# Mamba block and ternary FFN on one core: order of out_proj, GELU halves, their rounding, and GpSimd's remainder

**Profiler page.** One profiled execution on the slowest core, in us unless ns is written; L12 is line 12 of the kernel. 1 busy time (PEld: TensorE's weight loads), 2 busy tenths in 40 slices (PEclk: granted clock), 3 DMA queues, 4 the chain that ended last, 5 costly groups with the idle time before them and its releaser, 6 DMA issues.

```text
span 1958.1 us, 30115 instructions
## 1 busy us (share of the span) xinstructions
PE 1469.4 (75%) x9080; PEld 1282.1 (65%) x9080; DVE 1318.2 (67%) x1962; ACT 1242.6 (63%) x2622; POOL 1182.5 (60%) x1503
## 2 busy tenths in 40 slices
PE   4666678877777877877777878887787877876864
PEld 2222567767776777776776777776776777775764
DVE  2678876867668676867668676877668676866310
ACT  4454576767576676667577676758577676766443
POOL 1634657666657567676657667676667657666322
PEclk8787888888888888888788988888888987887977
DMA  3222100101001010101001010101001010000000
GB/s 109 97 81 70 33 23 18 41 23 35 20 23 40 18 37 23 40 18 40 19 18 41 23 36 24 34 24 34 25 18 40 24 35 24 29 23 29 2 7 6
DMA packets 38934, 63.76 MB, mean 33 GB/s; under 512 B 5216, under 2 KB 19424, under 8 KB 38640
## 3 DMA queue, kind: packets, MB, share of 16 engines
q10 hardware_dynamic: 18944, 33.83, 5.8%
q1 hardware_dynamic: 19696, 26.02, 4.1%
HBM read 55.38 MB, written 4.46 MB: 31 GB/s over the span
## 4 chain that ended last, share of the span: by engine, by line
PE 30%; POOL 28%; issue 17%; ACT 12%; DVE 10%; POOLq 1%; ACTq 1%; DVEq 0%; DMA 0%; SPq 0%
POOL S L468 16%; PE fP L612 8%; PE fP L613 7%; POOL Glo L539 5%; PE sT L636 5%; DVE S L1118 4%; PE hP L600 3%; PE fP L600 3%; ACT dA L865 2%; DVE acc L1132 2%; PE fP L733 2%; PE fP L734 2%; POOL S L471 1%; POOL x L549 1%; ACT Rw L1028 1%
## 5 line engine op out<-in xcount | busy, mean ns | idle before, releaser
L468 POOL TENSOR_TENSOR S<-X,Bs 128x1024 f32<-128x1024 f32 x256 | 610.0, 2383 | 374.6 <-PE sT L636 271.2
L1118 DVE TENSOR_TENSOR_SCAN S<-dA,S 128x512 f32<-128x512 f32 x512 | 621.3, 1214 | 172.9 <-ACT dA L865 106.9
L865 ACT ACTIVATE dA<-delta,A 128x255 f32<-128x255 f32 x1024 | 446.8, 470 | 423.9 <-DVE S L1118 261.2
L612 PE MATMUL fP<-Ghi,w_h 128*128 128x256 f32 x2048 | 567.0, 312 | 117.8 <-POOL Glo L539 80.1
L613 PE MATMUL fP<-Glo,w_h 128*128 128x256 f32 x2048 | 539.2, 298 | 0.0
L612 PEld LDWEIGHTS fP<-Ghi,w_h 128*128 128x128 f32 x2048 | 427.5, 209 | 138.0 <-POOL Glo L539 72.6
L1132 DVE SCALAR_TENSOR_TENSOR acc<-sT,CT,acc 128x512 f32<-128x512 f32 x480 | 350.4, 733 | 202.3 <-PE sT L636 201.6
L636 PE MATMUL sT<-ident,S 128*128 128x128 f32 x2048 | 354.6, 306 | 117.9 <-DVE acc L1132 101.7
L613 PEld LDWEIGHTS fP<-Glo,w_h 128*128 128x128 f32 x2048 | 427.7, 209 | 0.0
L636 PEld LDWEIGHTS sT<-ident,S 128*128 128x128 f32 x2048 | 269.6, 157 | 190.1 <-DVE acc L1132 103.3
L539 POOL TENSOR_TENSOR Glo<-Rw,Ghi 128x1024 fp32r<-128x1024 f32 x96 | 225.8, 2354 | 194.4 <-ACT Ghi L1035 179.9
(11 more groups left out here) (137 smaller groups left out, 2036.2 us busy)
## 6 DMA issues: line engine op xcount, KB each, us to landing
Bs<-b_rows ACTq DMA_DIRECT2D x128, 256.0 KB, 3.1
Rw<-in_h SPq DMA_DIRECT2D x11, 512.0 KB, 3.2
xh<-in_x SPq DMA_DIRECT2D x16, 256.0 KB, 2.8
xt<-in_x SPq DMA_DIRECT2D x16, 256.0 KB, 2.9
out<-x SPq DMA_DIRECT2D x16, 256.0 KB, 2.2
x<-in_h SPq DMA_DIRECT2D x5, 512.0 KB, 3.2
Rw<-in_w SPq DMA_DIRECT2D x4, 512.0 KB, 4.6
w_in<-in_in_proj SPq DMA_DIRECT2D x1, 1024.0 KB, 5.7
```

Source lines behind the costliest of these rows:

```text
L468: pool.tensor_tensor(s[:, :, :], X[par][:, :, :], row[:, None, :].broadcast_to([P, DT, T]), ALU.mult).then_inc(scan_pool.sem, 1)
L612: pe.matmul(dst, w[:, i, cols_], hi[:, i, :], start=(j == 0), stop=False)
L865: a = act.activation(dA[half][:, i, 1:], delta[par][:, d, 1:], ACT.Exp, scale=A[:, d * N + n:d * N + n + 1])
L1118: a = dve.tensor_tensor_scan(pair, dA[half][:, :, :].rearrange("p d t -> p (d t)"), pair, 0.0, ALU.mult, ALU.add)
```

**Old kernel.**

| | before |
|---|---|
| median of 3 runs (lowest to highest) | 1962.97 us (1961.39 to 1963.79) |
| the profiled execution's own time / its span | 1959.91 / 1958.1 us |
| mean granted TensorE clock | 0.842 |
| busy: PE / DVE / ACT / POOL | 1469.4 / 1318.2 / 1242.6 / 1182.5 us |
| chain that ended last, by engine | PE 30%, POOL 28%, issue 17%, ACT 12%, DVE 10% |

**Task.**

```python
# Mamba block, on layernorm(x); d_inner 512, 16 states
h = x * rsqrt(mean(x * x) + EPS) * norm_w
u, z = split(h @ in_proj_w.T, 2)
uc = silu(conv_b + causal_conv(u, conv_w))
dt, Bm, Cm = split(uc @ x_proj_w.T, [dt_rank, dt_rank + N])
dt = softplus(dt @ dt_proj_w.T + dt_proj_b)
hcur = exp(dt * A) * hprev + dt * Bm * uc        # scan over the tokens, for each state
y = (einsum('bdn,bn->bd', hcur, C_t) + uc * D) * silu(z)
attn = y @ out_proj_w.T + x
# around both: x = x + layernorm(block(layernorm(x)))
# FFN
h = silu(tlin(x, w1_w, w1_s)) * tlin(x, w2_w, w2_s)       # 1024 wide
h = gelu(tlin(h, h1_w, h1_s))                              # 1024 x 1024
h = gelu(tlin(h, h2_w, h2_s))                              # 1024 x 1024
ffn = tlin(h, w3_w, w3_s)                                  # back to 256
```

**Change tried.**

- The product with `w_out` moves one half step ahead (hs 4 to 3) and, on TensorE, in front of the first block of the second hidden layer. Its PSUM bank in `USES` moves in front of `h2_0`, so that `h2_1` now waits for `out`'s reader (`o_add`). The steps of ScalarE, VectorE and GpSimd that serve it (`o_base`, `o_add` and statistics, its layernorm, `o_norm`) move one half step ahead too.
- In both hidden layers ScalarE applies GELU to the low half and rounds that half around the scaling of the last block (block 7): GELU low, scale block 7, round low, GELU high, table load. Before, all blocks were scaled, both GELUs run, the table loaded, and the low half was rounded one half step later.
- At hs 1 and 13 GpSimd forms the second remainder (`Glo`, high half) ahead of X*B of the state due there; before it came behind it.

```diff
@@ -189,9 +189,10 @@
         carry_act = Steps(sem("carry_act"), [f"h{n}" for n in range(N)])
         tail_act = Steps(sem("tail_act"),
                          ["o_base", "o_norm", "xf", "xf_hi"] + [f"a{m}" for m in range(HM)]
-                         + ["silu1", "silu0", "hi0_1", "hi0_0"] + [f"h1_{m}" for m in range(HM)]
-                         + ["gelu1_0", "gelu1_1", "hi1_0", "hi1_1"])
-        end_act = Steps(sem("end_act"), [f"h2_{m}" for m in range(HM)] + ["gelu2_0", "gelu2_1", "hi2_0", "hi2_1", "w3", "norm"])
+                         + ["silu1", "silu0", "hi0_1", "hi0_0"] + [f"h1_{m}" for m in range(HM - 1)]
+                         + ["gelu1_0", f"h1_{HM - 1}", "hi1_0", "gelu1_1", "hi1_1"])
+        end_act = Steps(sem("end_act"), [f"h2_{m}" for m in range(HM - 1)]
+                        + ["gelu2_0", f"h2_{HM - 1}", "hi2_0", "gelu2_1", "hi2_1", "w3", "norm"])
         head_pe = Steps(sem("head_pe"), ["hT", "z0", "z1", "u0", "u1", "xp", "cT", "d0", "d1"])
         turn_pe = Steps(sem("turn_pe"), [f"t{t}_{n}" for n in range(N) for t in range(TT)])
         tail_pe = Steps(sem("tail_pe"),
@@ -281,7 +282,7 @@
                     return c - 1, m
 
 
-        USES = (["yT0", "yT1", "h2_0", "h2_1", "out"] + [f"h2_{m}" for m in range(2, HM)] + ["xfT", "w3"] + [f"a{i}" for i in range(HM // 2)]
+        USES = (["yT0", "yT1", "out"] + [f"h2_{m}" for m in range(HM)] + ["xfT", "w3"] + [f"a{i}" for i in range(HM // 2)]
                 + [f"b{i}" for i in B_ORDER] + [f"h1_{m}" for m in range(HM)])
 
         def ring(par, use):
@@ -539,8 +540,8 @@
                 return pool.tensor_tensor(Glo[:, rows, :], Rw[:, rows, :], Ghi[:, rows, :].bitcast(F32), ALU.subtract)
 
             def tail_step(f, fp, hs):
-                if hs in (6, 8):
-                    s, row = ("o", 0) if hs == 6 else ("x", 6)
+                if hs in (5, 8):
+                    s, row = ("o", 0) if hs == 5 else ("x", 6)
                     pool.wait_ge(tail_vec.sem, tail_vec.at(f, f"{s}_aggr"))
                     normal(tail_ln, f, f"{s}_", tmv, tsm, row)
                 if hs == 7:
@@ -575,9 +576,11 @@
                     n = hs // 2
                     if scan and hs == 9:
                         carry_in(c, 1, False if seq_start is None else seq_start)
+                    if end and hs in (1, 13):
+                        end_step(c - 2, par, hs)
                     if scan and hs % 2 == 1 and n + 2 < N:
                         front(c, par, n + 2)
-                    if end:
+                    if end and hs not in (1, 13):
                         end_step(c - 2, par, hs)
                     if tail:
                         tail_step(c - 1, 1 - par, hs)
@@ -753,7 +756,7 @@
                                 mm = pe.transpose(ring(1 - fp, f"yT{i}")[:, d, t * P:(t + 1) * P],
                                                   acc[:, t, (2 * i + d) * P:(2 * i + d + 1) * P], ident[:, :])
                         mm.then_inc(tail_pe.sem, 1)
-                if hs == 4:
+                if hs == 3:
                     pe.wait_ge(tail_vec.sem, tail_vec.at(f, "yz1"))
                     steps, chunk, name = last_reader(f + 1, "out")
                     pe.wait_ge(steps.sem, steps.at(chunk, name))
@@ -809,9 +812,11 @@
                         turn(c, par, n - 1, hs % 2)
                     if tail and n == 0:
                         turn(c - 1, 1 - par, N - 1, hs % 2)
+                    if tail and hs == 3:
+                        tail_step(c - 1, 1 - par, hs)
                     if end:
                         end_step(c - 2, par, hs, tail)
-                    if tail:
+                    if tail and hs != 3:
                         tail_step(c - 1, 1 - par, hs)
                     if head:
                         head_step(c + 1, 1 - par, hs)
@@ -978,11 +983,11 @@
                 act.preload_act_table_set(LN_EXP)
 
             def tail_step(f, fp, hs):
-                if hs == 3:
+                if hs == 2:
                     act.wait_ge(xt_in.sem, xt_in.at(f, "landed"))
                     act.wait_ge(end_pool.sem, end_pool.at(f - 2, "sum"))
                     normed(o, xt, mr[fp], 0).then_inc(tail_act.sem, 1)
-                if hs == 7:
+                if hs == 6:
                     act.wait_ge(tail_ln.sem, tail_ln.at(f, "o_nmr"))
                     normed(o, o, tsm, 0).then_inc(tail_act.sem, 1)
                 if hs == 10:
@@ -1009,24 +1014,29 @@
                     act.wait_ge(tail_vec.sem, tail_vec.at(f, f"b{(half + 1) * HM // 2 - 1}"))
                     act.copy(Ghi[:, rows, :], Rw[:, rows, :]).then_inc(tail_act.sem, 1)
                 if 25 <= hs < 32:
-                    for m in ((hs - 25,) if hs < 31 else (HM - 2, HM - 1)):
-                        if m == 0:
-
-                            act.wait_ge(tail_pool.sem, tail_pool.at(f, "lo0_0"))
-                        act.wait_ge(tail_pe.sem, tail_pe.at(f, f"h1_{m}"))
-                        act.activation(Rw[:, m, :], ring(1 - fp, f"h1_{m}")[:, 0, :], ACT.Copy,
-                                       scale=c_("h1_s", m)).then_inc(tail_act.sem, 1)
+                    m = hs - 25
+                    if m == 0:
+
+                        act.wait_ge(tail_pool.sem, tail_pool.at(f, "lo0_0"))
+                    scaled(f, tail_act, tail_pe, f"h1_{m}", m, ring(1 - fp, f"h1_{m}"), c_("h1_s", m))
                 if hs == 31:
-                    gelu(f, tail_act, f"h1_{HM - 1}", tail_pe)
-
-            def gelu(c, steps, done, products):
-
-                act.wait_ge(products.sem, products.at(c, done))
+                    m = HM - 1
+                    gelu(f, tail_act, f"h1_{HM // 2 - 1}", 0)
+                    scaled(f, tail_act, tail_pe, f"h1_{m}", m, ring(1 - fp, f"h1_{m}"), c_("h1_s", m))
+                    round_half(f, tail_act, "gelu1_0", 0)
+                    gelu(f, tail_act, f"h1_{m}", 1)
+                    act.preload_act_table_set(LN_EXP)
+
+            def scaled(c, steps, products, name, m, bank, scale):
+
+                act.wait_ge(products.sem, products.at(c, name))
+                act.activation(Rw[:, m, :], bank[:, 0, :], ACT.Copy, scale=scale).then_inc(steps.sem, 1)
+
+            def gelu(c, steps, done, half):
+
+                rows = slice(half * HM // 2, (half + 1) * HM // 2)
                 act.wait_ge(steps.sem, steps.at(c, done))
-                low, high = slice(0, HM // 2), slice(HM // 2, HM)
-                act.activation(Rw[:, low, :], Rw[:, low, :], ACT.Gelu).then_inc(steps.sem, 1)
-                act.activation(Rw[:, high, :], Rw[:, high, :], ACT.Gelu).then_inc(steps.sem, 1)
-                act.preload_act_table_set(LN_EXP)
+                act.activation(Rw[:, rows, :], Rw[:, rows, :], ACT.Gelu).then_inc(steps.sem, 1)
 
             def round_half(c, steps, done, half):
 
@@ -1035,20 +1045,22 @@
                 act.copy(Ghi[:, rows, :], Rw[:, rows, :]).then_inc(steps.sem, 1)
 
             def end_step(g, gp, hs):
-                if hs in (0, 1):
-                    round_half(g, tail_act, f"gelu1_{hs}", hs)
-                if hs in (12, 13):
-                    round_half(g, end_act, f"gelu2_{hs - 12}", hs - 12)
+                if hs == 0:
+                    round_half(g, tail_act, "gelu1_1", 1)
+                if hs == 12:
+                    round_half(g, end_act, "gelu2_1", 1)
                 if 4 <= hs < 12:
                     m = hs - 4
                     if m == 0:
 
                         act.wait_ge(end_pool.sem, end_pool.at(g, "lo1_1"))
-                    act.wait_ge(end_pe.sem, end_pe.at(g, f"h2_{m}"))
-                    act.activation(Rw[:, m, :], ring(gp, f"h2_{m}")[:, 0, :], ACT.Copy,
-                                   scale=c_("h2_s", m)).then_inc(end_act.sem, 1)
+                    if m == HM - 1:
+                        gelu(g, end_act, f"h2_{HM // 2 - 1}", 0)
+                    scaled(g, end_act, end_pe, f"h2_{m}", m, ring(gp, f"h2_{m}"), c_("h2_s", m))
                 if hs == 11:
-                    gelu(g, end_act, f"h2_{HM - 1}", end_pe)
+                    round_half(g, end_act, "gelu2_0", 0)
+                    gelu(g, end_act, f"h2_{HM - 1}", 1)
+                    act.preload_act_table_set(LN_EXP)
                 if hs == 15:
                     act.wait_ge(end_pe.sem, end_pe.at(g, "w3"))
                     act.copy(o[:, :, :], ring(gp, "w3")[:, :, :]).then_inc(end_act.sem, 1)
@@ -1199,7 +1211,7 @@
                         dve.wait_ge(tail_vec.sem, tail_vec.at(f, f"y_d{i}"))
                         dve.tensor_tensor(z[fp][:, 2 * i:2 * i + 2, :], ring(1 - fp, f"yT{i}")[:, :, :],
                                           z[fp][:, 2 * i:2 * i + 2, :], ALU.mult).then_inc(tail_vec.sem, 1)
-                if hs == 6:
+                if hs == 5:
                     dve.wait_ge(tail_act.sem, tail_act.at(f, "o_base"))
                     dve.wait_ge(tail_pe.sem, tail_pe.at(f, "out"))
```

**Outcome.** The kernel now needs 3.9% less time.

The changed kernel takes 1886.03 us (median of 4 runs, 1884.17 to 1891.26) against 1962.33 us for the one before. The ratio is 0.9612 (95% interval 0.9591 to 0.9634): 76 us less, 3.9%.

What follows compares the result with a forecast made beforehand. No engine bounds it alone: in each pass of about 110 us the two GELUs leave TensorE waiting. 1.2 + 0.9 = 2.1 us over some 14 passes, about 29 us, less other waits: 24 us, so 1939 us, between 1918 and 1966.

Steps and rivals of the forecast that it cites:

- what the last product's wait is worth: Second GELU: last product no longer held by the second remainder, about 1.9 us a pass, net 0.9 after z's delay.
- The loss at z: Second GELU: the 1.03 us cast moves ahead of the table load and z's copy, 1.0 us lost a pass.
- The term of the first stage: Start of a pass, out_proj's order and first GELU: the transpose ahead of 1083.00 comes about 1.2 us earlier.
- The count: Whole kernel: 2.1 us a pass over some 14 full passes, about 29 us, less some for other waits.
- the deduction: Whole kernel: other waits (B loads, decays) take back some of about 29 us, leaving 24 us.
- The rival in the prediction: Out_proj all at slow clock (7.5 us), block 1 waits, z's delay stays: 1 us lost a pass, 1978 us; slower 0.17.

**Why the gain was three times the forecast.**

**The main cause.** The last FFN product stood still in its middle until GpSimd had formed the second half's remainder. Over ten passes of the old kernel that remainder was ready 3.0 us after the product's start; with the change it is ready 0.6 us ahead of it. ScalarE rounds the low half before its table load, so GpSimd can form the first remainder earlier (it starts 7.0 us ahead of the product in place of 4.5), and GpSimd forms the second one ahead of X*B instead of behind it. The product went from 6.89 us to 4.03 in a pass. With this wait alone taken out of the old kernel and no instruction moved (the product then reads the low half's remainder a second time and leaves out the high half's), the time fell from about 1965 to 1917.6 us. With the second GELU's part alone (all of the change that serves the second hidden layer) it fell to 1912.2, and with all but that part only to 1953.1. So 47 to 51 of the 76 us are this wait and what hangs on it, taken out first; taken out last, with all but the second GELU's part changed, the same wait is worth 68 us (1953.1 to 1885.3).

**The step that failed: what the last product's wait is worth.** The prediction gave it 1.9 us a pass, less 1.0 us for the later copy of z, net 0.9. Alone, the second GELU's part gave 3.4 us a pass (110.6 to 107.2). Three things were missed.

- The idle time was about right in the mean of ten passes (1.85 us; 1.43 in the pass that was read), but the clock behind it was put at nothing. The one pass that was read had its 24 matmuls after the wait at the full clock. In the next pass the matmul went from 0.28 to 0.42 us (granted 0.62 in that stretch), and passes of the two kinds alternate: 5.5 to 6.3 and 7.7 to 8.0 us for the product. The mean saved is 6.89 - 4.03 = 2.86 us, so about 1.0 us of it is the slower clock. No run separates the two.
- The loss at z was 0.65 us rather than 1.0 in the mean, and by the product's start only 0.14 us of it was left (57.19 to 57.33). The granted clock from 48 to 52 us of the pass was 0.94 there in place of 0.84.
- What waits for the product's end gained more than the end itself. The end came 2.72 us earlier with the part alone (2.86 less 0.14), and the pass became 3.37 us shorter. The next X*B on GpSimd waits for TensorE's transposes behind the product or for a ScalarE copy that stands behind the copy of the product's result; it begins 0.7 to 0.8 us after the product's end in both kernels (at 64.8 and 62.1 us of the pass). ScalarE's wait at the copy of the result fell from 74.1 to 30.1 us in the whole kernel. Where the last 0.65 us are won was not tried apart.

The Trainium skill's page "TensorE: Matmul & The Clock Gate" says, under "HAM oscillation — how this bites in real kernels", that in a loop which waits for data (there a DMA) between bursts of matmuls the array falls back to its slow clock, and the next burst starts cold. One trace agrees: with all of the second GELU put back, a wait of 3.48 us was followed at once by matmuls of 0.41 to 0.42 us in place of 0.28. In the old kernel the fall came only 1.1 us after the matmuls had resumed.

**The term of the first stage.** The prediction credited out_proj's order and the first GELU together with 1.2 us a pass. X*B of state 4 did come 1.6 us earlier, and the details were near: out_proj took 5.7 us in the pass shown (about 6 forecast), and block 1 of the second hidden layer waited 1.4 us for `o_add` (about 1.5 forecast). But with the rest of the change in place the whole credit belongs to the first GELU's part. With out_proj put back the kernel took 1884.6 us against 1886.0, and X*B of state 4 came 1.95 us earlier than before, not 1.6. With out_proj in front, TensorE waits for z, runs most of it at the lower clock (granted 0.62 over the product in the pass shown), and has another slow stretch later in the second layer (granted 0.71 from 36 to 40 us of a pass, against 1.00 with out_proj put back). It then holds a better clock from 48 to 52 us (0.98 against 0.74), and the last product ends at the same place (59.7 and 59.8 us). Why that second slow stretch appears was not tried apart.

**The parts do not add.** The first GELU's part was worth 28 us on top of the second GELU's part (1912.2 to 1884.6), and 26 us with out_proj's move as well (1886.0). With the second GELU as before, it and the move together gave only 10 us (1963.4 to 1953.1): the last product began 2.3 us earlier in the pass and ended where it had, at 64.1 us, after a wait of 3.49 us in place of 1.85 in the mean. Taking that wait out of the same kernel brought it to 1885.3. A sum of separate terms cannot show this; a wait that ends last decides what an earlier stage is worth. Neither the first GELU's part nor out_proj's move was run alone.

**The count.** The prediction took 14 passes and deducted 5 us for other waits. The count was near; what the deduction stood for was not traced. From the first pass's X*B of state 0 to the last pass's, the change saves 60 us of the profiled span (1660.2 to 1600.4); in the ten passes that were averaged it is 4.43 us a pass. The other 16 of the 76 us are saved from there to the end, in the last pass and the work behind its scan (241 us before, 225 after), for which the prediction had no term.

**The rival in the prediction** (1978 us: the slow clock lasts through all of out_proj, 7.5 us, and block 1 waits at that clock) did not come true: out_proj took 5.7 us, and the blocks behind it ran at the full clock (granted 1.00). What the move did cost was no more than it gave.

**GpSimd's order** was half of the effect: with it alone put back, at both hidden layers, the kernel took 1926.0 us, 40 of the 76 us more than with the whole change.

**What to carry to other kernels.**

Where a product stops in its middle for one half of its input, price the wait together with the clock behind it and with what waits for the product's end; here 1.9 us of idle time were worth 3.4 us a pass. Read several passes before a row is taken as typical: here about every second one was 2 us worse than the one that was read. Before an earlier stage is given a gain, find the next wait that would swallow it.

**What was not expected of the hardware.**

A wait of only 2.05 us inside the last product was followed by a fall to the lower clock, 1.1 us after matmuls had resumed (0.28 to 0.42 us each), while a wait of 1.43 us in the pass before was not. The length of the wait alone does not tell which: in the same trace one of 1.95 us was not followed by a fall, and with GpSimd's order put back waits of 1.90 us were followed by either. The 16 out_proj matmuls of a pass had a mean of 389 ns behind two blocks of products, and of 542 ns directly behind an idle stretch, 4.97 us long in the pass shown.

Scaling and rounding between the two GELUs needed no further table load: both traces hold 102 of them, 1283 ns each. The Trainium skill's page "ScalarE: Activation LUTs" says, under "Table sets: the hidden batching unit", that cheap functions such as copy are in every set; the count agrees.
